# Order of the logits' tiles, the first head's row, and the heads' rows in two groups, in a four-layer graph network

### What is the reference?

```python
def _adj_from_feats(Xa, W1, W2, W3):            # layer 3, twice (P_TOP 0.9)
    logits = (Xa @ W1) @ W2 @ (Xa @ W3).T / TAU
    order = jnp.argsort(-logits, axis=1)
    vals = jnp.take_along_axis(logits, order, axis=1)
    csum = jnp.cumsum(jax.nn.softmax(vals, axis=1), axis=1)
    k_i = jnp.sum(csum < P_TOP, axis=1) + 1     # keep the largest that hold 0.9
    ...
    return jax.nn.softmax(masked, axis=1)
for s in range(2):
    A = _adj_from_feats(Xa, W1, W2, W3)
    Xf, Xa = R @ Xf, A @ Xa
    Z = Z + (Xf @ U1s[s] + Xa @ U2s[s])
...
Wh = jnp.einsum('nf,hfd->hnd', x, W)            # layer 4, heads h
e_src = jnp.einsum('hnd,hd->hn', Wh, a1)
e_dst = jnp.einsum('hnd,hd->hn', Wh, a2)
e = leaky_relu(e_src[:, :, None] + e_dst[:, None, :], 0.2)
att = softmax(where(adj > 0, e, NEG), axis=-1)
h = elu(einsum('hnm,hmd->hnd', att, Wh))        # then a small MLP
```

### What was edited?

Logits, row maxima and exponentials go through the tiles in the order 2 to 8, 0, 1, 9, 10. VectorE takes eight row maxima, begins its search when tiles 2 to 8 have their exponentials, and takes the last three maxima between passes of the first round, which writes its scratch to SBUF. The places of the product's additions change. The first head's destination row is spread by TensorE from one partition into PSUM, in chunks, and the maxima over it are taken in two parts of 512 and 842 columns, joined by one operation; four transposes and the first chunk lie inside the last attention product. The rows of heads 0 to 5 are formed and sent through DRAM ahead of the maxima of heads 6 and 7, those of heads 6 and 7 behind them. `end_stage` is gone; single semaphores stand in its place, and memsets move from VectorE to GpSimd.

```diff
+LOGIT_ROWS = list(OWN_ROWS) + [0, 1, 9, 10]
+ROWS_AT_START = len(OWN_ROWS) + 1
...
+CUT = 512
...
+    FIRST_SCRATCH = [view(oPT, N // 2).bitcast(BF16), scratch0]
...
-    AB = [[view(oF[3] + (2 * b + i) * NP, N) for i in range(2)] for b in range(2)]
...
-    junk = [view(o + i * 704, N // 2).bitcast(BF16) for o, m in ((oST, 4), (oF[3] + 2 * NP, 2), (oXA, 1), (oHT, 1), (oWQK, 1)) for i in range(m)]
-    junk.append(ps[:, 1536:1536 + N])
+    junk = [view(o + i * 704, N // 2).bitcast(BF16) for o, m in ((oST, 4), (oWQK, 1)) for i in range(m)]
...
+    HIGH_ROW = [view(oF[3] + 2 * NP, N), view(oF[3], N)]
+    LOW_ROW = [view(oF[3] + 3 * NP, N), view(oF[3] + NP, N)]
+    FIRST_HEADS = 6
+    HEAD_GROUPS = (slice(0, FIRST_HEADS), slice(FIRST_HEADS, HEADS))
+    DRAM_ROWS = (slice(8, 20), slice(20, 24))
...
-    P_ADDED = ([8, 9, 10, 11, 11, 12, 13, 14, 15, 16, 16], [6, 8, 9, 11, 12, 14, 15, 16, 17, 18, 20])
+    P_ADDED = ([8, 9, 10, 11, 12, 13, 14, 15, 15, 16, 16], [7, 8, 10, 11, 13, 14, 15.5, 16, 17, 19, 20])
...
-            e.wait_ge(S["ed_row"], 1)
+            e.wait_ge(S["ed_row"], 2)
             e.dma_start(rows_dram[0:8, :], QKT[0:8, :]).then_inc(S["rows_out"], 16)
             e.wait_ge(S["rows_out"], 16)
-            for b in range(2):
-                e.dma_start(DB[b], rows_dram[b:b + 1, 0:N].to_broadcast([P, N])).then_inc(S[f"db{b}_in"], 16)
+            e.dma_start(DB[1], rows_dram[1:2, 0:N].to_broadcast([P, N])).then_inc(S["db1_in"], 16)
+            e.dma_start(DB[0], rows_dram[2:3, 0:N].to_broadcast([P, N])).then_inc(S["db0_in"], 16)
             for h in range(2, HEADS):
                 for t in range(2 + 4 * (h - 2), min(2 + 4 * (h - 1), NT)):
                     load_mask_t(t)
-                e.wait_ge(S["dmax_kept"], h - 1)
-                e.dma_start(DB[h % 2], rows_dram[h:h + 1, 0:N].to_broadcast([P, N])).then_inc(S[f"db{h % 2}_in"], 16)
-            e.wait_ge(S["ab_rows"], 1)
-            e.dma_start(rows_dram[8:24, :], QKT[0:16, :]).then_inc(S["rows_out"], 16)
-            e.wait_ge(S["rows_out"], 32)
-
+                if h > 2:
+                    e.wait_ge(S["dmax_kept"], h - 1)
+                    e.dma_start(DB[h % 2], rows_dram[h:h + 1, 0:N].to_broadcast([P, N])).then_inc(S[f"db{h % 2}_in"], 16)
             def load_ab(h, b):
-                for i in range(2):
-                    e.dma_start(AB[b][i], rows_dram[bass.ds(h + 8 + 8 * i, 1), 0:N].to_broadcast([P, N])).then_inc(S[f"ab{b}_in"], 16)
+                for i, row in enumerate((HIGH_ROW[b], low_staged(h))):
+                    r = dram_row(h, i)
+                    e.dma_start(row, rows_dram[r:r + 1, 0:N].to_broadcast([P, N])).then_inc(S[f"ab{b}_in"], 16)
+
+            def store_ab(group):
+                rows = DRAM_ROWS[group]
+                e.wait_ge(S["ab_rows"], group + 1)
+                e.dma_start(rows_dram[rows, :], QKT[0:rows.stop - rows.start, :]).then_inc(S["rows_out"], 16)
+                e.wait_ge(S["rows_out"], 16 * (group + 2))
+            store_ab(0)
             load_ab(0, 0)
+            e.wait_ge(S["dmax_kept"], HEADS)
             load_ab(1, 1)
-            end_stage(e, 10)
...
-            end_stage(e, 10)
-            e.memset(encT[:, :, N:NP], 0.0)
-            e.memset(QKT[:, N:NP], 1.0).then_inc(S["pads_ready"], 1)
+            e.wait_ge(S["wh_done"], NT)
+            for b in range(2):
+                e.memset(WS[b][:, :, (1 - b) * HD:(2 - b) * HD], 1.0).then_inc(S["pads_ready"], 1)
+            e.memset(encT[:, :, N:NP], 0.0).then_inc(S["pads_ready"], 1)
+            e.wait_ge(S["mask_done"], 2 * NT)
 
             for h in range(HEADS):
+                if h == 1:
+                    e.wait_ge(S["rows_out"], 48)
+                    e.memset(QKT[:, N:NP], 1.0).then_inc(S["pads_ready"], 1)
...
+            def stage_q(s, i):
+
+                t = LOGIT_ROWS[i]
+                if NT * s + i >= 2:
+                    e.wait_ge(S["logits"], NT * s + i - 1)
+                e.activation(QS[i % 2][ATTN:, :], QKT[0:ATTN, t * P:(t + 1) * P], ACT.Copy).then_inc(S["q_staged"], 1)
 
             def softmax(s):
-                def body(t, b, p):
-                    if not isinstance(t, int) or t < NT - 1:
-                        stage_q(s, t + 1, 1 - b)
-                    e.wait_ge(S["nmax"], NT * s + t + 1)
-                    e.activation(E[:, t, :], ps[:, b * 1536:b * 1536 + N], ACT.Exp, bias=col(nmax, t), accum_out=col(Zs, t)).then_inc(S["exp_done"], 1)
-                return body
+                stage_q(s, 0)
+                for i, t in enumerate(LOGIT_ROWS):
+                    if i < NT - 1:
+                        stage_q(s, i + 1)
+                    e.wait_ge(S["nmax"], NT * s + i + 1)
+                    at_ = i % 2 * 1536
+                    e.activation(E[:, t, :], ps[:, at_:at_ + N], ACT.Exp, bias=nmax[:, t:t + 1], accum_out=Zs[:, t:t + 1]).then_inc(S["exp_done"], 1)
...
+            def keep_ed(first, last):
+                e.wait_ge(S["ed_turned"], 1 + (first > 0))
+                e.activation(QKT[0:8, first:last], ps[0:8, 1536 + first:1536 + last], ACT.Copy).then_inc(S["ed_row"], 1)
...
             h4(1, 4, 7)
+            keep_ed(0, CUT)
             root_of(2, 7)
...
-            e.wait_ge(S["ed_turned"], 1)
-            e.activation(QKT[0:8, :], ps[0:8, 1536:1536 + NP], ACT.Copy).then_inc(S["ed_row"], 1)
+            keep_ed(CUT, NP)
...
+            def keep_ab(group):
+                rows = DRAM_ROWS[group].stop - DRAM_ROWS[group].start
+                e.wait_ge(S["ab_turned"], group + 1)
+                e.wait_ge(S["rows_out"], 16 * (group + 1))
+                e.activation(QKT[0:rows, :], ps[0:rows, 0:NP], ACT.Copy).then_inc(S["ab_rows"], 1)
+            keep_ab(0)
+            e.wait_ge(S["pads_ready"], 7)
...
+                if h == 0:
+                    keep_ab(1)
...
+            def row_max(s, i):
+                t = LOGIT_ROWS[i]
+                e.wait_ge(S["logits"], NT * s + i + 1)
+                e.tensor_reduce(out=nmax[:, t:t + 1], in_=ps[:, i % 2 * 1536:i % 2 * 1536 + N], op=ALU.max, axis=AX_X, negate=True).then_inc(S["nmax"], 1)
...
-            def halve(rows, r):
+            def halve(rows, r, scratch=OWN_SCRATCH, beside={}):
...
+                    if j in beside:
+                        row_max(*beside[j])
...
-                tiles(row_max(s))(e)
-                e.wait_ge(S["exp_done"], NT * (s + 1))
+                for i in range(ROWS_AT_START):
+                    row_max(s, i)
+                e.wait_ge(S["exp_done"], NT * s + len(OWN_ROWS))
                 begin_own(OWN_ROWS)
                 for r in range(ROUNDS):
-                    halve(OWN_ROWS, r)
+                    if r == 0:
+                        halve(OWN_ROWS, r, FIRST_SCRATCH, {0: (s, 8), 2: (s, 9), 4: (s, 10)})
+                        e.wait_ge(S["exp_done"], NT * (s + 1))
+                    else:
+                        halve(OWN_ROWS, r)
...
+            def maxima(row, first, last, kept):
+                for t in range(NT):
+                    if steps[0] < NT:
+                        e.wait_ge(S["mask_done"], t + 1)
+                    if steps[0] >= len(junk):
+                        e.wait_ge(S["dmax_step"], steps[0] - len(junk) + 1)
+                    e.tensor_tensor_reduce(out=junk[steps[0] % len(junk)][:, 0:last - first], in0=row[:, first:last],
+                                           in1=mneg[:, t, first:last], scale=1.0, scalar=4 * FAR,
+                                           op0=ALU.add, op1=ALU.max, accum_out=kept[:, t:t + 1]).then_inc(S["dmax_step"], 1)
+                    steps[0] += 1
...
+                if h:
+                    e.wait_ge(S[f"db{b}_in"], 16 * ((h + 1) // 2))
+                    maxima(DB[b], 0, N, Dst[b])
+                else:
+                    wide = ps[:, 1536:1536 + N]
+                    e.wait_ge(S["ed_wide"], 1)
+                    maxima(wide, 0, CUT, Dst[0])
+                    e.wait_ge(S["ed_wide"], 3)
+                    e.wait_ge(S["scores_kept"], 3)
+                    maxima(wide, CUT, N, Dst[2])
...
+            def head_scores(group):
+                hs = HEAD_GROUPS[group]
+                d, a, c = Dm[:, :, hs], c1[:, :, hs], c2[:, :, hs]
+                link(e.scalar_tensor_tensor(out=d, in0=d, scalar=0.5 * FAR, in1=d, op0=ALU.is_gt, op1=ALU.mult))
+                link(e.tensor_tensor(out=a, in0=d, in1=es[:, :, hs], op=ALU.add))
+                link(e.scalar_tensor_tensor(out=c, in0=a, scalar=ALPHA, in1=a, op0=ALU.mult, op1=ALU.max))
+                link(e.tensor_tensor(out=abc[group][:, :, 0, :], in0=es[:, :, hs], in1=c, op=ALU.subtract))
+                e.scalar_tensor_tensor(out=abc[group][:, :, 1, :], in0=es[:, :, hs], scalar=ALPHA, in1=c,
+                                       op0=ALU.mult, op1=ALU.subtract).then_inc(S["ab_ready"], 1)
 
             for h in range(HEADS):
-                e.wait_ge(S[f"db{h % 2}_in"], 16 * (h // 2 + 1))
```

(109 more changed lines are left out.)

21 lines of the change are left out of this document (4 added, 17 removed).

### What does the profiler show before the change?

One profiled execution on the slowest core, in us unless ns is written; L12 is line 12 of the kernel. 1 busy time (PEld: TensorE's weight loads), 2 busy tenths in 40 slices (PEclk: granted clock), 3 DMA queues, 4 the chain that ended last, 5 costly groups with the idle time before them and its releaser, 6 DMA issues.

```text
span 1725.1 us, 13619 instructions
## 1 busy us (share of the span) xinstructions
PE 1382.1 (80%) x3984; PEld 670.1 (39%) x3984; DVE 1430.5 (83%) x2091; ACT 1109.4 (64%) x1749; POOL 663.7 (38%) x487
## 2 busy tenths in 40 slices
PE   6999989987999560777899999769796005998998
PEld 3444445533444230453344444334452002444443
DVE  6655666459999999993999999999959996989874
ACT  3301224359999999944899999998346004777762
POOL 0000002106666647400566666640000006999960
PEclk9999999999999875889999999879889557999999
DMA  7601232010021000000200010403024102112111
GB/s 291 248 0 67 101 125 92 30 38 1 0 67 67 17 1 0 1 0 0 83 17 34 34 51 17 156 1 124 27 101 150 48 16 67 65 49 82 50 36 65
DMA packets 30175, 104.38 MB, mean 61 GB/s; under 512 B 4976, under 2 KB 5872, under 8 KB 29976
## 3 DMA queue, kind: packets, MB, share of 16 engines
q1 hardware_dynamic: 30104, 103.56, 17.0%
HBM read 97.69 MB, written 5.86 MB: 60 GB/s over the span
## 4 chain that ended last, share of the span: by engine, by line
DVE 37%; PE 36%; issue 11%; POOL 8%; ACT 7%; DMA 1%; SPq 0%; ACTq 0%; DVEq 0%; POOLq 0%
PE ps L1403 10%; DVE ps L1114 8%; POOL arena L466 7%; DVE arena L1114 7%; DVE arena L1304 7%; PE ps L1430 5%; PE ps L1477 4%; DVE ps L1226 2%; PE ps L1731 2%; PE ps L1636 2%; PE ps L1499 2%; PE ps L1538 2%; PE ps L1447 2%; DVE arena L1219 1%; DVE arena L1228 1%
## 5 line engine op out<-in xcount | busy, mean ns | idle before, releaser
L1403 PE MATMUL ps<-arena 128*128 128x512 f32 x858 | 379.4, 599 | 9.0 <-ACT arena L650 7.2
L457 POOL TENSOR_SCALAR arena<-arena 128x1 f32<-128x1 f32 x192 | 182.7, 952 | 260.0 <-ACT arena L572 258.5
L572 ACT ACTIVATE arena<-arena 128x1354 bf16<-128x1354 f32 x192 | 273.5, 1424 | 8.4 <-POOL arena L451 2.4
L1114 DVE SCALAR_TENSOR_TENSOR ps<-arena 128x1354 f32<-128x1354 f32 x168 | 273.9, 1630 | 0.6
L1114 DVE SCALAR_TENSOR_TENSOR arena<-arena 128x1354 bf16<-128x1354 f32 x168 | 272.6, 1623 | 0.4
L580 ACT ACTIVATE arena<-arena 128x1354 bf16<-128x1354 f32 x192 | 270.8, 1410 | 0.0
L1403 PEld LDWEIGHTS ps<-arena 128*128 128x128 f32 x858 | 164.0, 192 | 212.5 <-issue 200.6
L458 POOL TENSOR_SCALAR arena<-arena 128x1 f32<-128x1 f32 x192 | 235.8, 1228 | 18.6
L1731 PE MATMUL ps<-arena 128*128 128x512 f32 x528 | 209.4, 555 | 34.9 <-ACT arena L842 20.0
L466 POOL TENSOR_TENSOR arena<-arena 128x1354 f32<-128x1354 f32 x68 | 219.8, 3265 | 13.8 <-DVE arena L1366 13.8
L1499 PE MATMUL ps<-arena 128*128 128x512 f32 (+2 forms) x568 | 189.5, 485 | 16.0 <-ACT arena L658 8.7
(11 more groups left out here) (195 smaller groups left out, 1924.1 us busy)
## 6 DMA issues: line engine op xcount, KB each, us to landing
arena<-adjT_blocks SPq DMA_DIRECT2D x44, 704.0 KB, 4.0
arena<-score_rows SPq DMA_DIRECT2D x24, 677.0 KB, 4.1
arena<-adj_rows SPq DMA_DIRECT2D x22, 704.0 KB, 5.1
arena<-adjT_rows SPq DMA_DIRECT2D x22, 704.0 KB, 5.4
arena<-L_gnn_U SPq DMA_DIRECT2D x4, 1024.0 KB, 9.3
x_spill<-arena SPq DMA_DIRECT2D x1, 2816.0 KB, 9.1
arena<-x_spill SPq DMA_DIRECT2D x1, 2816.0 KB, 11.2
arena<-x SPq DMA_DIRECT2D x1, 2048.0 KB, 11.0
```

The costliest lines, as they stand in the source:

```text
L457: step(e.tensor_scalar(ge[:, c], signs[:, c], float(N), mid[:, c], ALU.add, ALU.mult))
L572: e.activation(ACT_SCRATCH[0], E[:, t, :], ACT.Sign, bias=mid[:, t:t + 1], accum_out=signs[:, t:t + 1]).then_inc(S["act_sum"], 1)
L1114: e.scalar_tensor_tensor(out=OWN_SCRATCH[passes[0] % 2], in0=E[:, t, :], scalar=mid[:, t:t + 1], in1=E[:, t, :], op0=ALU.is_gt, op1=ALU.mu ...
L1403: last = e.matmul(acc, lhs[:, k, :], rhs[:, k, :], start=(k == 0), stop=(k == NT - 1 and not last_open))
```

### How long did it take before?

| | before |
|---|---|
| time, median of 3 (lowest to highest) | 1730.52 us (1728.57 to 1731.0) |
| profiled execution's own time | 1726.97 us |
| its span in the profile | 1725.1 us |
| busy: TensorE, VectorE, ScalarE, GpSimd | 1382.1, 1430.5, 1109.4, 663.7 us |
| VectorE, neighbours' maximum (line 1304), 80 of 88 | 1565 ns each, 13.8 us idle ahead of them |
| GpSimd, mask addition (line 466), 68 | 3265 ns each, 219.8 us |
| mean granted TensorE clock | 0.909 of full speed |

### What happened to the run time?

New time over old: 0.9832, so faster.

The changed kernel takes 1699.41 us (median; 1698.91 to 1700.43) where the kernel before took 1729.55 us (1727.41 to 1731.0) beside it on the same chip: a ratio of 0.9832, 95% interval 0.9819 to 0.9845, or 30.1 us less. The profiled execution of after took 1699.65 us; its span is 27.5 us shorter than before's.

The account below looks back on a forecast made before the run. VectorE was taken to bound both searches and the heads' preparation, GpSimd's mask additions the heads behind. Terms +0.7 - 2.6 - 8 - 12 = -22 us gave 1708.5 us, range 1702 to 1715.

Parts of the forecast that it names:

- the term for layer 3's two steps: Logits and search in layer 3: +0.7 us in the first step, -2.6 us in the second.
- layer 4: Stage of the heads: -8 us for the first head and -12 us for the groups, 20 us gained.
- The rows of the heads in two groups: Layer 4: six heads' rows turned and fetched while VectorE reduces heads 6 and 7; gap shrinks to about 2, -12 us.
- The first head's row: Layer 4: 512 columns run while VectorE is idle, the rest from about 1283 after a shorter copy and two matmuls; -8 us.
- reading PSUM: First head's maxima in layer 4: reading their row from PSUM costs perhaps 1 us.
- The step that failed: Layer 3, step one: earlier search gains about 7 us, but ScalarE's search about 3 us later gives it back; +0.7 us.
- step two: Layer 3: product additions depend on ScalarE's copies; first moves a round back, others come nearly as early as copies allow; -2.6 us.
- The rival on the other side: ScalarE's later start costs 3 us per step, GpSimd's mask additions slow by a seventh, +31 us: near 1748 us; chance slower 0.02.

### Why the prediction missed by 9 us, with most of its mechanisms right

The forecast was 1708.5 us with a range of 1702 to 1715; the kernel took 1699.41 us. The direction and the larger half were right; the term for layer 3's two steps was mis-sized. Of the 9.1 us, 5.6 lie in those steps (7.5 us gained, 1.9 forecast) and 1.9 in layer 4 (21.9 gained, 20 forecast); 1.7 are the time before itself, 1730.52 us when the forecast was made and 1728.83 beside the runs that these gains come from.

**The main cause of the gain is layer 4.** With layer 4 alone changed the kernel took 1706.96 us against 1728.83: 21.9 of the 30 us. The forecast had 20 for it.

- *The rows of the heads in two groups* were forecast at -12 us; the traces give -13.5, and with the rows put back into one piece the kernel took 12.4 us more. Mechanism and size were right. It is overlap: transposes, copy, store, load and copy, 15.6 us in a row behind the last maximum, run for six of the heads while VectorE still takes maxima for the last two, and the gap shrinks to 1.2 us. The common stop that went away was worth at most about 0.3 us: without it, but in one piece, the gap was 15.6 us instead of 15.85.
- *The first head's row* was forecast at -8 us, measured in the traces at -5.7. What is saved is the first part, 512 of 1354 columns, taken while VectorE had nothing else: the second part takes 10.58 us where the whole took 16.5, 5.9 us less. The trip through DRAM, left out, saved 3.0 us that were lost again at once. From the end of ScalarE's copy to the next maximum it took 6.2 us before (1282.31 to 1288.54), and two chunks on TensorE still take 3.2 (1276.70 to 1279.94), with the granted clock at 0.50 there; but the copy itself comes 3.2 us later, counted from the last selection, 1.7 us of it because the last attention's addition waits 2.09 us, and before 0.36, behind the work put into TensorE's stream. The forecast put the second part at about 1283, counted as in the kernel before; it began at 1279.94, and as everything ahead of the stage came 8.4 us earlier, that is 1288.3 in the same count, where the whole reduction had begun at 1288.54. The 1 us that the forecast set aside for reading PSUM shows in no run. With the row put back through DRAM the kernel took 11.2 us more, not 5.7; 1.8 us of that go with the lower clock which TensorE was granted in that build, and no run shows that part to be a gain of the row itself. About 2 us of the difference lie outside this stage, 1.2 of them spread between executions.

**The step that failed** was this one: "the last exponential, and with it ScalarE's own search, comes about 3 us later ... So I expect step one to give the gain back: +0.7", and beside it -2.6 for step two. The two steps together were put at -1.9 us; the traces give -7.0 (-2.0 and -5.0, from the first row maximum on), the runs -7.5 (1706.96 with the old steps, 1699.41 with the new). The delay of ScalarE's search was right; what was wrong is that it would last, and that nothing else had changed in these steps.

- It passed over a part of the diff: three loops became straight code. Alone, in the kernel before, that gave 2.8 us (1.0 to 4.5); with the old order, putting the loops back cost 3.5. A trip of the loop over two tiles took 6.45 us, straight code 6.04, so 1.6 us a step until the search begins. Of step two's 5.0 us about 2.6 are this, and only the rest is the order, for which 2.6 were forecast.
- ScalarE's search did start as late as was feared: counted from the first row maximum, its last exponential began 34.9 us on (381.74) where it was 33.5 before (381.69), and its search 38.3 us on where it was 35.4, 2.8 us later. With straight code in the old order it was 33.8, so the new order alone costs 4.4 there, and the straight code takes 1.6 back. But the lag wasn't carried to the end: in the same count it was 2.2 us at 552, ScalarE led by 0.4 at 557, and by 2.1 from 609 to the end of its search. ScalarE's search isn't a clock of its own. Its steps go through GpSimd's small operations, which are held up by VectorE's passes and fall where those leave room (the rows are in the last section), and at about 610 it copies a tile whose transpose waits for VectorE's last additions: these began at 605.25 before and 601.74 in the change, the copy at 609.36 and 605.86, so ScalarE follows VectorE there. That goes only so far: with the additions moved a round later the last of them began at 595.59 and the copy came at 607.48 without a wait, 260.4 us after the first row maximum where it was 259.1 in the change, so there ScalarE's own pace was the limit. How much of the lost lag is due to GpSimd's steps and how much to the additions, no run separates.

What the forecast had right there: the 13 us by which VectorE's search starts earlier, counted from the first row maximum, are mostly given back. With the additions moved a round later, VectorE selected its first tile 6.1 us earlier still and the kernel took 1699.23 us, no less: it waited 4.26 and 3.32 us for transposes that stand in TensorE's stream behind attention tiles, which in turn wait for copies in ScalarE's slots (3.06 us ahead of one of them). So of some 12 us by which the new order brings the search forward in each step, 4.0 us in both together reach the end (1703.42 with the old order in straight code).

**The rival on the other side**, mask additions slowed by the new transfers, didn't come about: 3266 ns each, 219.8 us in all, as before.

### What carries over to other kernels?

Look first for a chain of small steps through several engines and DRAM that stands between two stages of one engine: cutting its data so that most of it can go while the earlier stage still runs took 15.85 us down to 1.2, while taking away the common stop at the same place gave at most 0.3. An engine's earlier start in a long stage is worth only what the next engine's slots let through, so follow the lead through the trace to the wait that absorbs it before putting a number to it. And read all of a diff: a loop unrolled on the way was worth nearly as much as the new order that it was written for.

### What did the runs show of the hardware?

**GpSimd's small operations and VectorE's passes.** The same addition on 128x2 elements takes 1.41 us or 0.22 us. GpSimd's timeline and then VectorE's, before:

```profile
557.07 1.41 POOL L450 TENSOR_SCALAR arena<-arena 128x2 f32<-128x2 f32 x1
...
556.78 1.62 DVE L1114 SCALAR_TENSOR_TENSOR arena<-arena 128x1354 bf16<-128x1354 f32 x1
```

and after:

```profile
556.42 0.22 POOL L462 TENSOR_SCALAR arena<-arena 128x2 f32<-128x2 f32 x1
...
556.32 0.75 DVE L1179 SCALAR_TENSOR_TENSOR arena<-ps,arena 128x512 f32<-128x512 f32 x1
```

Before, it started within a pass whose two inputs are in SBUF, and ended at 558.48, 0.08 us after that pass (558.40). After, it fell beside an addition that reads PSUM, and ran through. The Trainium skill's page "SBUF — State Buffer", section "SBUF: two separate sides", says that VectorE and GpSimd share a pair of ports as "an exclusive lock, not a bandwidth split", for VectorE operations with two SBUF inputs among others, and that the loser blocks for the whole instruction; these rows agree. Busy time of GpSimd is then partly waiting: the same 384 small operations of the searches took 418.5 us before and 393.3 after, which accounts for the fall of GpSimd's busy time from 663.7 to 640.1 us.

**Loops.** A loop over pairs of tiles on three engines that wait for each other cost 0.4 us a trip. The Trainium skill's page "Advanced Engine Details and Errata", section "Control Flow Timing", gives about 108 ns for a compare-and-branch; that is a quarter of it. Whose share the rest is, and whether it is branch or register work, no run here separates.

**The clock in small matmuls.** In one build the granted clock was 0.53 in 1262 to 1271, with TensorE busy all the time by the records, and 1.00 in the like stretch of before; eight small matmuls took 1.52 us instead of 0.80. The stretch from these matmuls to the copy of their results took 17.4 us in that build and 15.65 before, 1.8 us more.

**Maxima whose row lies in PSUM** were not clearly slower: starts lie 0.61 us apart at 512 columns and 0.96 at 842, against 1.50 at 1354 with the row in SBUF, that is 1.2, 1.1 and 1.1 ns a column.
